# A transformer block: the passage from attention to feed-forward reordered on four engines, and the layer-norm statistics of every superblock moved

### Which function is being tuned?

```python
ada = (c @ W_ada + b_ada)[:, None, :]
shift1, scale1, gate1, shift2, scale2, gate2 = jnp.split(ada, 6, axis=-1)
h = _layernorm(x) * (1.0 + scale1) + shift1
Q, K, V = heads(h @ Wq + bq), heads(h @ Wk + bk), heads(h @ Wv + bv)
attn = jax.nn.softmax(jnp.einsum('bqhd,bkhd->bhqk', Q, K) / np.sqrt(HEAD_DIM), axis=-1)
x = x + gate1 * (merge(jnp.einsum('bhqk,bkhd->bqhd', attn, V)) @ Wo + bo)
h = _layernorm(x) * (1.0 + scale2) + shift2
return x + gate2 * (jax.nn.gelu(h @ W1 + b1, approximate=False) @ W2 + b2)
```

### What was edited?

The statistics that DVE makes in attention are made between the two score reductions of a round instead of behind the second, and one round later from unit 4 on, so that unit 11's are made in the passage and those of unit 15 in the feed-forward part. POOL makes the rstd and the normalized tile of units 11 and 12 behind the low part of unit 10 instead of ahead of it. W1 and W2 have a semaphore each, are split a round apart, and the first `up` waits for W1's parts alone. ACT makes one small Gelu of its own ahead of the last two copies of probabilities, copies both ahead of the first hidden tile, and copies the last attention output ahead of the fourth. Two pairs of PE steps change places.

```diff
--- before.py
+++ after.py
@@ -67,7 +67,7 @@
         kmask2, kbias2 = sb("kmask2", [P, KM]), sb("kbias2", [P, KM])
         adaT = sb("adaT", [D, 6, B])
         ident = sb("ident", [P, P])
-        zeros = sb("zeros", [P, 1])
+        zeros, gelu_table = sb("zeros", [P, 1]), sb("gelu_table", [P, 1])
         bn = sb("bn", [P, GROUPS, 6])
         mv = sb("mv", [P, GROUPS, 2])
         var, rstd = sb("var", [P, GROUPS]), sb("rstd", [P, GROUPS])
@@ -106,8 +106,8 @@
 
         x_in = [sem(f"x_in{t}") for t in range(NS)]
         x0_in = [sem(f"x0_in{i}") for i in range(2)]
-        (cond_in, ada01_in, ada25_in, wk_in, wq_in, wv_raw_in, wo_in, w_late_in) = map(sem, (
-            "cond_in", "ada01_in", "ada25_in", "wk_in", "wq_in", "wv_raw_in", "wo_in", "w_late_in"))
+        (cond_in, ada01_in, ada25_in, wk_in, wq_in, wv_raw_in, wo_in, w1_in, w2_in) = map(sem, (
+            "cond_in", "ada01_in", "ada25_in", "wk_in", "wq_in", "wv_raw_in", "wo_in", "w1_in", "w2_in"))
         rows_in = [sem(f"rows_in{i}") for i in range(2)]
         (scale2_ready, id_zero, id_ready, zeros_ready, vx_ones, vexp_zero, wv_ready) = map(sem, (
             "scale2_ready", "id_zero", "id_ready", "zeros_ready", "vx_ones", "vexp_zero", "wv_ready"))
@@ -243,10 +243,10 @@
                 if t < 3:
                     load_x(t + 5)
                 if t == 3:
-                    sp.dma_start(w1_sb[:, :], W1).then_inc(w_late_in, 16)
+                    sp.dma_start(w1_sb[:, :], W1).then_inc(w1_in, 16)
                 if t == 4:
                     sp.dma_start(w2_sb[:, :].rearrange("p (c d) -> p c d", c=FC),
-                                 W2.rearrange("(c p) d -> p c d", p=P)).then_inc(w_late_in, 16)
+                                 W2.rearrange("(c p) d -> p c d", p=P)).then_inc(w2_in, 16)
 
             for t in range(NS - 1):
                 sp.wait_ge(y_ready, t + 1)
@@ -374,29 +374,25 @@
                 if t > 0:
                     rstd_units(t + 3)
                     normalize(t + 3)
-                if t == NS - 1:
-                    rstd_units(NS + 3)
+                if t == 5:
+                    pool.wait_ge(ff_whi_ready, 1)
+                    pool.tensor_tensor(w1_lo[:, :], w1_sb[:, :], w1_hi[:, :], ALU.subtract).then_inc(ff_wlo_ready, 1)
                 if t == 6:
                     pool.wait_ge(ff_whi_ready, 2)
-                    for lo, whole, hi in ((w1_lo, w1_sb, w1_hi), (w2_lo, w2_sb, w2_hi)):
-                        pool.tensor_tensor(lo[:, :], whole[:, :], hi[:, :], ALU.subtract).then_inc(ff_wlo_ready, 1)
+                    pool.tensor_tensor(w2_lo[:, :], w2_sb[:, :], w2_hi[:, :], ALU.subtract).then_inc(ff_wlo_ready, 1)
 
             for t in range(NS):
                 attend(t)
 
             def feed(t):
-                if t == 0:
-                    normalize(NS + 3)
-                elif t > 1 and t + 11 < UNITS:
-                    if t + 11 > UNITS - 3:
-                        rstd_units(t + 11)
+                if 0 < t < UNITS - 11:
+                    rstd_units(t + 11)
                     normalize(t + 11)
                 shift(t + 10)
+                low_of_h(t + 10)
                 if t == 0:
-                    rstd_units(NS + 4)
-                    normalize(NS + 4)
-                    rstd_units(NS + 5)
-                low_of_h(t + 10)
+                    rstd_units(NS + 3)
+                    normalize(NS + 3)
 
             for t in range(NS - 2):
                 feed(t)
@@ -518,6 +514,8 @@
                 split_product(ps_ff[c], (w1_hi, w1_lo), slice(c * P, (c + 1) * P), t, ff_ps, NS)
 
             def down(t, c):
+                if c == 0 and t == 0:
+                    pe.wait_ge(ff_wlo_ready, 2)
                 if c == 0 and t > 1:
                     pe.wait_ge(z2_ready, t - 1)
                 if c == 0 and t == 1:
@@ -632,7 +630,7 @@
                 if t + 1 < NS:
                     project_q(t + 1)
                 else:
-                    pe.wait_ge(ff_wlo_ready, 2)
+                    pe.wait_ge(ff_wlo_ready, 1)
                     pe.wait_ge(k_ready, NS - 1)
                     up(0, 0)
                 values(n - 1)
@@ -642,12 +640,12 @@
                 attn_transposes(t - 1)
                 if t + 1 < NS:
                     project_v(t + 1)
+                else:
+                    pe.wait_ge(vx_ready, NS)
+                    up(0, 1)
                 prob_transposes(n, 1)
                 if t + 2 < NS:
                     project_k(t + 2)
-                if t + 1 == NS:
-                    pe.wait_ge(vx_ready, NS)
-                    up(0, 1)
                 out_project(t - 1)
                 values(n)
                 if t + 1 < NS:
@@ -666,8 +664,8 @@
             pe.wait_ge(probT_ready, 2 * PAIRS)
             down(0, 0)
             values(PAIRS - 1)
+            up(1, 0)
             down(0, 1)
-            up(1, 0)
             attn_transposes(NS - 1)
             down(0, 2)
             up(1, 1)
@@ -788,9 +786,8 @@
                     act.wait_ge(v_ps, u - 1)
                 nc.scalar.activation(h_hi[u % 2][:, :], hT[u % 2][:, :], ACT.Copy).then_inc(hhi_ready, 1)
 
-            def high_of_weights(parts):
-                for hi, whole in parts:
-                    nc.scalar.activation(hi[:, :], whole[:, :], ACT.Copy).then_inc(ff_whi_ready, 1)
+            def high_of_weights(hi, whole):
+                nc.scalar.activation(hi[:, :], whole[:, :], ACT.Copy).then_inc(ff_whi_ready, 1)
 
             def gelu(t, c):
                 act.wait_ge(ff_ps, t * FC + c + 1)
@@ -865,19 +862,23 @@
                 exps(n + 1)
                 if t + 2 < NS:
                     mask_k(t + 2)
+                if t == 4:
+                    act.wait_ge(w1_in, 16)
+                    high_of_weights(w1_hi, w1_sb)
                 if t == 5:
-                    act.wait_ge(w_late_in, 32)
-                    high_of_weights(((w1_hi, w1_sb), (w2_hi, w2_sb)))
+                    act.wait_ge(w2_in, 16)
+                    high_of_weights(w2_hi, w2_sb)
 
             for t in range(1, NS):
                 attend(t)
+            nc.scalar.activation(gelu_table[:, :], zeros[:, :], ACT.Gelu)
+            take_probT(PAIRS - 1, 0)
             gelu(0, 0)
-            take_probT(PAIRS - 1, 0)
             take_probT(PAIRS - 1, 1)
             gelu(0, 1)
             gelu(0, 2)
+            take_attnT(NS - 1)
             gelu(0, 3)
-            take_attnT(NS - 1)
 
             def feed(t):
                 for c in range(FC):
@@ -1072,8 +1073,6 @@
             less_max(1)
             scale_h(2)
             v_blocks(1)
-            stats_in(4)
-            finish_stats(4)
 
             def out_bias():
                 dve.wait_ge(biasT_ready, 2)
@@ -1087,6 +1086,16 @@
                     last = nc.vector.tensor_scalar(kTm[0][:, i, :], ps_k[:, :], kmask2[:, i:i + 1],
                                                    kbias2[:, i:i + 1], ALU.mult, ALU.add)
                 last.then_inc(k_ready, 1)
+
+            def first_groups(t):
+                dve.wait_ge(x_in[t], 16)
+                group_stats(t, 0)
+                group_stats(t, 1)
+
+            def later_groups(t):
+                dve.wait_ge(x2_ready, t + 1)
+                group_stats(t, 0)
+                group_stats(t, 1)
 
             def attend(t):
                 n = 2 * t
@@ -1095,26 +1104,29 @@
                     add_attention(t - 2)
                 if t == 1:
                     normalize_heads(0)
-                if t > 3:
-                    dve.wait_ge(x2_ready, t - 3)
-                    group_stats(t - 4, 0)
-                    group_stats(t - 4, 1)
+                if 1 < t < 5:
+                    first_groups(t + 3)
+                if t > 4:
+                    later_groups(t - 5)
                 if t == 1:
                     mask_k2()
                 normalize_heads(n - 1)
                 if t == 1:
                     out_bias()
+                if t == 1:
+                    first_groups(4)
+                if t < 5:
+                    group_stats(t + 3, 2)
+                    group_stats(t + 3, 3)
+                    finish_stats(t + 3)
+                else:
+                    group_stats(t - 5, 2)
+                    group_stats(t - 5, 3)
+                    finish_stats(NS + t - 5)
 
                 less_max(n + 1)
                 if t + 1 < NS:
                     v_blocks(t + 1)
-                if t < 4:
-                    stats_in(t + 4)
-                    finish_stats(t + 4)
-                else:
-                    group_stats(t - 4, 2)
-                    group_stats(t - 4, 3)
-                    finish_stats(NS + t - 4)
                 gate1(t - 1)
                 normalize_heads(n)
 
@@ -1129,13 +1141,13 @@
                 finish_stats(u)
 
             low_of_hid(0, 0)
-            later_stats(UNITS - 4, NS - 4)
+            later_stats(UNITS - 5, NS - 5)
             scale_h(NS + 2)
```

(6 more changed lines are left out.)

### Where does the old version spend its time?

How to read it: one execution, slowest core, us unless ns; L and a number is a source line. 1 busy time by engine, 2 the same in 40 slices (tenths; PEclk the granted TensorE clock), 3 DMA queues, 4 the chain that set the end, 5 groups by cost and what they waited for, 6 DMA issues and landing times.

```text
span 157.6 us, 5430 instructions
## 1 busy us (share of the span) xinstructions
PE 143.7 (91%) x2135; PEld 105.1 (67%) x2135; DVE 133.8 (85%) x299; ACT 116.4 (74%) x190; POOL 109.0 (69%) x121
## 2 busy tenths in 40 slices
PE   5976878979999999999998899799999999989992
PEld 5743356756767767777676667587688788858861
DVE  4997997897899899999899978997989986847863
ACT  1889746766986878868987469788497868498950
POOL 8879996555694765937758979799259797946000
PEclk9999999999999999999999999999999999999999
DMA  4850363075555645554454300000022020202213
GB/s 140 276 168 2 75 137 79 11 172 116 81 128 109 100 106 100 117 124 73 94 87 72 81 4 0 4 0 0 7 62 71 0 67 0 67 0 71 67 44 91
DMA packets 13543, 11.83 MB, mean 75 GB/s; under 512 B 1855, under 2 KB 11342, under 8 KB 13518
## 3 DMA queue, kind: packets, MB, share of 16 engines
q1 hardware_dynamic: 12158, 10.24, 29.5%
q10 hardware_dynamic: 1360, 1.25, 2.7%
HBM read 3.35 MB, written 2.10 MB: 35 GB/s over the span
## 4 chain that ended last, share of the span: by engine, by line
PE 50%; POOL 24%; issue 7%; ACT 6%; DVE 5%; ACTq 3%; DMA 2%; SPq 1%; POOLq 0%
PE ps_p L474 7%; PE ps_s L464 7%; PE ps_o L488 6%; POOL hT L323 4%; POOL h_lo L327 4%; POOL xn L310 4%; POOL xn L304 4%; PE ps_b L506 3%; ACTq L184 3%; POOL rstd L273 3%; PE ps_b L512 2%; PE ps_x L412 2%; PE ps_q L419 2%; PE ps_q L420 2%; PE ps_q L422 2%
## 5 line engine op out<-in xcount | busy, mean ns | idle before, releaser
L982 DVE TENSOR_TENSOR hid_lo<-hid,hid_hi 128x512 fp32r<-128x512 f32 x32 | 26.7, 839 | 8.1 <-ACT hid L801 7.9
L775 ACT ACTIVATE probT<-ps_p 128x512 f32<-128x512 f32 x32 | 19.2, 599 | 15.5 <-PE ps_p L474 15.1
L327 POOL TENSOR_TENSOR h_lo<-hT,h_hi 128x512 fp32r<-128x512 f32 x14 | 18.3, 1306 | 11.1 <-ACT h_hi L789 11.1
L474 PE MATMUL ps_p<-ident,prob 128*128 128x128 f32 x128 | 20.3, 281 | 3.5 <-ACT probT L775 3.5
L933 DVE TENSOR_REDUCE smax<-ps_s 128x32 f32<-128x1024 f32 x16 | 19.6, 1223 | 3.8 <-PE ps_s L464 3.6
L323 POOL TENSOR_TENSOR hT<-hT,adaT 128x512 f32<-128x512 f32 x15 | 17.4, 1160 | 7.0 <-DVE hT L917 6.4
L474 PEld LDWEIGHTS ps_p<-ident,prob 128*128 128x128 f32 x128 | 13.9, 140 | 12.3 <-issue 10.8
L940 DVE TENSOR_TENSOR sdif<-ps_s,smax 128x1024 f32<-128x1024 f32 x16 | 19.6, 1222 | 0.5
L464 PE MATMUL ps_s<-kexp,qT 64*32 64x256 f32 x512 | 17.5, 382 | 2.1 <-DVE sdif L940 0.7
L273 POOL TENSOR_TENSOR rstd<-var,minus_half 128x4 f32<-128x4 f32 (+1 forms) x17 | 17.7, 1041 | 1.5 <-DVE var L1016 0.4
L310 POOL TENSOR_TENSOR xn<-xn,rstd 128x512 f32<-128x512 f32 x15 | 16.6, 1107 | 1.1
(11 more groups left out here) (171 smaller groups left out, 357.5 us busy)
## 6 DMA issues: line engine op xcount, KB each, us to landing
kexp<-kTm SPq DMA_DIRECT2D x49, 64.0 KB, 2.4
vexp<-vx SPq DMA_DIRECT2D x32, 72.0 KB, 2.5
x_sb<-in_x_dram SPq DMA_DIRECT2D x7, 256.0 KB, 4.2
out_dram<-x_sb SPq DMA_DIRECT2D x7, 256.0 KB, 2.3
w_sb<-in_L_cond_W_dram SPq DMA_DIRECT2D x2, 256.0 KB, 3.0
kexp<-kTm ACTq DMA_DIRECT2D x7, 64.0 KB, 2.7
x_sb<-in_x_dram SPq DMA_DIRECT2D x2, 128.0 KB, 2.8
wada_sb<-in_L_cond_W_ada_dram ACTq DMA_DIRECT2D x1, 256.0 KB, 3.6
```

Of the source, the lines that this page charges most:

```text
L327: pool.tensor_tensor(h_lo[u % 2][:, :], hT[u % 2][:, :], h_hi[u % 2][:, :], ALU.subtract).then_inc(hlo_ready, 1)
L474: last = nc.tensor.transpose(ps_p[:, g * P:(g + 1) * P], prob[n % 2][:, o:o + P], ident[:, :])
L775: nc.scalar.activation(probT[n % 2][:, j, :], ps_p[:, :], ACT.Copy).then_inc(probT_ready, 1)
L982: nc.vector.tensor_tensor(hid_lo[:, c, :], hid[:, c, :], hid_hi[:, c, :], ALU.subtract).then_inc(hid_lo_ready, 1)
```

### How fast was the old version?

| | |
|---|---|
| time, two runs | 161.36 us median (159.87 to 162.84) |
| profiled execution | 159.4 us, span 157.6 us |
| busy share of the span | PE 91%, DVE 85%, ACT 74%, POOL 69% |
| granted TensorE clock | full speed in all 40 slices |
| chain that ended last | PE 50%, POOL 24%, issue 7%, ACT 6%, DVE 5% |
| POOL, mean of one: rstd (L273) / less mean (L304) / times rstd (L310) | 1041 / 1087 / 1107 ns |
| PE L412, one a superblock, starts (timeline) | 125.58, 131.96, 138.34 us |
| POOL, mean of one: shift (L323) / h_lo (L327) | 1160 / 1306 ns |

### What was predicted before the run?

POOL was taken to set the end from the passage to the seventh feed-forward superblock: +1.3 to +3.8 us, up to 1.8 us more from ACT, less 0.6 to 0.8 us, about +3.3 us, hence 164.3 us, range 160.6 to 167.5 us.

### Did it help?

The kernel now needs 2.9% more time.

The changed kernel takes 165.17 us (median of 11 runs, 163.78 to 168.13) where the kernel before takes 160.01 us (10 runs, 159.53 to 162.84): a ratio of 1.0294, 95% interval 1.0259 to 1.0329. It is slower, by about 4.7 us (2.94% of 160.01). The profiled execution took 164.01 us, its span is 162.2 us against 157.6 us. No engine has more to do; each is busy for about the time it was.

What follows compares the result with a forecast made beforehand.

Steps and rivals of the forecast that it cites:

- POOL's lost stock: Feed-forward start: POOL no longer has units 11 and 12 normalized before unit 10's low part; end +1.3 to +3.8 us.
- the sum: Whole kernel: POOL's later end and ACT's delay, less the passage's gain, make the time about 3.3 us longer.
- The stall at unit 11: PE's transposes of unit 11: a wait of 1 to 1.7 us for POOL's normalized tile, done at about 113.4 to 114.
- The way to unit 14: POOL after normalizing unit 11: 6.8 us to unit 11's low part, three units of 7.0 to 7.7, ending 141.5 to 144.
- ACT's new order: Passage: the last attention output's copy waits for PE, so unit 10's high part may come up to 1.8 us later.
- The gain that was set against it: Passage: first up product spared its 0.44 us weight wait, PE's swapped steps some 0.3 us; together 0.6 to 0.8 us.
- The statistics on DVE: Attention rounds: the statistics' new place costs DVE nothing over a round, with about 1 us of slack per half round.

### Why was the prediction right, and where its terms were off?

It forecast 164.3 us, slower by about 3.3 us, from POOL's lost stock; the kernel took 165.17 us against 160.01 us, a ratio of 1.0294, which is 4.7 us. The mechanism was right, the loss 1.4 us larger than the sum. That the time itself came within 1 us is partly luck: the sum started from about 161 us (164.3 less 3.3), since only two executions of the kernel before were known (159.87 and 162.84 us), and ten have a median of 160.01 us.

**The main cause.** The change made POOL give up two units that it used to normalize ahead of the feed-forward part. There POOL takes 7.4 to 7.7 us for a superblock that needs a normalized unit made (0.74 us of it waiting for ACT's high part), and PE 6.4 us. The kernel before met this with stock: in the passage, before POOL made the low part of unit 10, it had normalized units 11 and 12. The change put both behind that low part. POOL then idled 5.23 us in the passage, PE waited 2.60 us at the transposes of unit 11, and the low part of unit 14 came 4.63 us later, as did the end. This order alone, put into the kernel before with nothing else changed, gave 164.02 us, ratio 1.0284 (1.0218 to 1.035). Unit 11 alone put back into the changed kernel gave 161.22 us, ratio 1.0103 (1.0029 to 1.0177). That the stock is what counts is thereby shown, not only argued.

**The stall at unit 11.** It was forecast as 1 to 1.7 us, with `xn` done at 113.4 to 114; `xn` was done at 115.42 and the stall was 2.60 us. The high part of unit 10 came 1.0 us later, which the prediction had only as a separate addition of up to 1.8 us. And POOL's five steps from the start of the low part to `xn` took 5.7 us (109.71 to 115.42) where 4.8 to 5.2 had been put: the low part took 1.40 us, rstd 1.56 us against its mean of 1041 ns, the second step of normalize 1.37 us, each of them in part beside a low part of a hidden tile on DVE. This term was too small.

**The way to unit 14.** The prediction had POOL end the low part of unit 14 at 141.5 to 144, against 140.2 before, so 1.3 to 3.8 us later without ACT's delay. It ended at 144.83 (143.56 and 1.27), 4.63 us later; less the 1.0 us of the high part that is 3.6 us, near the upper end. Behind unit 11 the three units took 7.38, 7.39 and 7.72 us, inside the 7.0 to 7.7 allowed but for 0.02.

**ACT's new order.** The prediction let it delay the high part of unit 10 by up to 1.8 us, because the copy of the last attention output now waits for PE ahead of the fourth hidden tile. That wait was 1.77 us and the high part came 1.0 us later, but not all of this is ACT's: counted from the low part of unit 9, it came after 15.12 us in the changed kernel (93.84 to 108.96), 14.75 us with POOL's order alone and ACT as before, and 14.78 us before. By this count ACT's order costs some 0.35 us of it (0.6 us in the run that had the passage's order alone: 93.14 to 108.51). In the end it moved nothing that can be measured: the passage's new order with the weights' split, alone, gave a ratio of 1.0018 (0.9971 to 1.0065).

**The gain that was set against it.** Taking away the wait for the weights and swapping PE's steps was priced at 0.6 to 0.8 us off the end. This is the step that failed, and not for want of the gain: the first `up` had waited 0.44 us for the weights' low parts and now waits for nothing, and from the last score product but one to the last it takes 4.48 us (87.64 to 92.12) where it took 5.13 (86.82 to 91.95), 0.65 us less. But the gain does not get past the passage. From the last score product but one to the high part of unit 10, on which POOL's further work hangs, it takes 21.32 us in the changed kernel and 21.56 us with the passage's order alone, against 21.14 us before and 21.53 us with POOL's order alone. Of the 1.4 us that the sum was short, this is one half; the other is that POOL's path to unit 14, ACT's delay included, was 4.6 us longer where the sum needed about 4.0.

The rounds ahead of the last are 0.82 us late in the changed kernel's trace. This begins at the third score product, and the change is not shown to be its cause. The kernel with POOL's order alone has the same program up to there as the kernel before and starts its third at 24.59; the kernel with the statistics' new places and POOL's order starts its last but one at 86.81. Three score products on PE, the third, the last but one and the last, of the kernel before and then of the changed one:

```profile
23.90 1.10 PE L464 MATMUL ps_s<-kexp,qT 64*32 64x256 f32 x32
...
86.82 1.10 PE L464 MATMUL ps_s<-kexp,qT 64*32 64x256 f32 x32 [0.62 <-issue]
...
91.95 1.09 PE L464 MATMUL ps_s<-kexp,qT 64*32 64x256 f32 x32
```

```profile
24.43 1.10 PE L460 MATMUL ps_s<-kexp,qT 64*32 64x256 f32 x32 [0.40 <-issue]
...
87.64 1.10 PE L460 MATMUL ps_s<-kexp,qT 64*32 64x256 f32 x32 [0.82 <-issue]
...
92.12 1.09 PE L460 MATMUL ps_s<-kexp,qT 64*32 64x256 f32 x32
```

**The statistics on DVE.** The prediction had their new place cost nothing, with about 1 us of slack in a half round. That is not quite so in the last round: DVE's second score reduction starts at 93.77 against 93.15 us, 0.45 us beyond the scores' own delay of 0.17. ACT's last exponentials then wait 0.24 us for DVE, and PE's transposes of their result at 97.36 wait 0.42 us, where the trace of the kernel before shows neither wait. What it costs in the end is not settled: with the statistics and POOL's order but the passage as before the ratio was 1.0394 (1.0307 to 1.0482), against 1.0284 (1.0218 to 1.035) without the statistics, and 1.0294 for the whole change.

### What carries over to other kernels?

When two engines differ in pace over a stretch, look at what the slower one has finished when the stretch begins: its idle time ahead of that is not idle time but the place where the stock is made. In a fixed program order, put work that has its inputs ahead of an instruction that will wait, above all on the engine that is the slow one afterwards; here unit 11's two calls alone, moved past one instruction, were worth about 3 us (1.0294 less 1.0103 of 160 us; the two intervals taken together leave it between 1.7 and 4.4 us). And busy shares do not show it: POOL's was 69% before and 67% after.

### What did the runs show of the hardware that had not been expected?

POOL's steps stretch beside certain steps of DVE, and DVE's beside POOL's. In the changed kernel, POOL and DVE at about 114 us:

```profile
113.17 1.34 DVE L983 TENSOR_TENSOR hid_lo<-hid,hid_hi 128x512 fp32r<-128x512 f32 x1
```

DVE's `hid_lo`, the low part of a hidden tile, took 1.34 us here and 0.69 us at 106.83, while POOL stood. POOL's second step of normalize, which started at 114.05 within it, took 1.37 us, and 1.04 us at 125.22 beside DVE's statistics. Likewise POOL's shift took 1.05 us in attention and mostly 1.43 to 1.50 us in the feed-forward part. The Trainium skill, "SBUF — State Buffer", section "SBUF: two separate sides", says that a DVE step with two SBUF inputs and a GpSimd step that reads SBUF exclude each other for whole instructions. Both steps here read two SBUF tiles. The trace agrees as far as it goes: both are longer where they meet; it does not show the port. It matters for the sum: POOL's pace of 7.4 to 7.7 us was measured beside DVE's load of this kernel and is not POOL's pace alone.

A Gelu of its own made the table load neither cheaper nor earlier. It takes 1.28 us in both kernels, and in both it starts right behind the last exponentials: at 96.74 before, where they end at 96.73, and at 97.33 after, where they end at 97.31. The Trainium skill, "ScalarE: Activation LUTs", section "What ACT_TABLE_LOAD costs", gives 1283 ns for it, and the trace agrees.

```profile
97.33 1.28 ACT L874 ACT_TABLE_LOAD   x1
```
